# Narrow attention quads taken in pairs, part of their subtraction moved to ScalarE, and other buffers in the rope quads

## The edit

- Narrow quads, in pairs: the heads of an even and the following odd quad are accumulated in one PSUM bank (the values' tile has zeros around the eight columns and the ones, so that the two quads fill neighbouring columns), and copied, transposed and divided once for both. This comes one slot later, and after the scores and the transposes in TensorE's order.
- Narrow quads, shared subtraction: VectorE subtracts in three of the four score banks, and ScalarE adds the negated maximum in the fourth, with two calls that stand between the two halves of the preceding exponentials. Slots right after the second half of an MLP's first projection, or after an undivided one, are left out.
- A third buffer for the exponentials in narrow quads, in memory of the wide stages.
- Attention outputs of narrow layers, and what hangs on them, come one slot later, the second MLP projection of a divided MLP two slots after the first; in some places the norm's statistics wait two more slots.
- Rope quads: VectorE multiplies the cosines with ScalarE's copy in SBUF, where it read the projection in PSUM, and the bank is free after the copy.
- Rope quads: the outputs are transposed back in two tiles of 64 rows, in two banks, as plain wide quads had it.

```diff
@@ schedule
 def attention_out_slot(i):
-    return FIRST[i] + (QUADS + 1 if is_wide(i) else QUADS + 2)
+    return FIRST[i] + (QUADS + 1 if is_wide(i) else QUADS + 3)
 def down_slot(i):
-    return up_slot(i, 1) + 1
+    return up_slot(i, 1) + (2 if in_halves(i) else 1)
+def stats_slot(i):
+    at = out_slot(i)
+    return at + 2 if not is_mlp(i) and is_narrow(i) and attention(i) % 2 == 0 and at + 2 in QUAD else at
+def pair_end(n):
+    return n in NARROW_NO and QUAD[n][1] % 2 == 1
+def shared(n):
+    return n in NARROW_NO and not any(half == 1 or not in_halves(i) for i, half in ups_at(n - 1))
+PROBS_AT = {n: QUAD_NO[n] % (3 if n in NARROW_NO else 2) for n in sorted(QUAD)}
...
@@ who frees a bank
             if kind == "qk":
                 if i in ROPE_NO:
-                    return by_cos_ready, 2 * ROPE_NO[i] + key[2] + 1
+                    return unrotated_ready, 2 * ROPE_NO[i] + key[2] + 1
...
@@ ScalarE
+            def shift_last(n):
+                k = QUAD_NO[n]
+                act.wait_ge(top_ready, k + 1)
+                if k >= 2:
+                    act.wait_ge(turned_ready, k - 1)
+                for b in range(NB):
+                    last = nc.scalar.activation(shifted[k % 2][:, 3 * NB + b, :], ps[:, SCORE + 3, b * P:(b + 1) * P], ACT.Identity,
+                                                bias=top[k % 2][:, 3 * NB + b:3 * NB + b + 1])
+                last.then_inc(last_shifted_ready, 1)
...
             for n in range(START, END):
-                if n - 2 in NARROW_NO:
-                    copy_heads8(n - 2)
                 if n - 1 in QUAD:
-                    exponents(n - 1)
+                    exponents(n - 1, 0)
                 for i in back8_at(n):
                     take_back8(i)
+                if n in SHARED_NO:
+                    shift_last(n)
+                if n - 1 in QUAD:
+                    exponents(n - 1, 1)
+                if pair_end(n - 2):
+                    copy_heads8(n - 2)
...
@@ ScalarE, take_back
-                if n in PLAIN_NO:
-                    for half in range(2):
-                        dst = oT[e % 2][:, 2 * q:2 * q + 2, :].rearrange("p g (b h n) -> p h (g b) n", b=NB, n=HALF)[:, half]
-                        nc.scalar.copy(dst, ring(("back", n, half))[:, 0:W].rearrange("p (j n) -> p j n", n=HALF)
-                                       ).then_inc(oT_ready, 1)
-                else:
-                    nc.scalar.copy(oT[e % 2][:, 2 * q:2 * q + 2, :], ring(("back", n, 0)).rearrange("p (g c) -> p g c", g=2)
+                for half in range(2):
+                    dst = oT[e % 2][:, 2 * q:2 * q + 2, :].rearrange("p g (b h n) -> p h (g b) n", b=NB, n=HALF)[:, half]
+                    nc.scalar.copy(dst, ring(("back", n, half))[:, 0:W].rearrange("p (j n) -> p j n", n=HALF)
                                    ).then_inc(oT_ready, 1)
...
@@ VectorE, shift
-                nc.vector.tensor_tensor(shifted[k % 2][:].rearrange("p (h b) m -> p h b m", h=banks), score_blocks(n),
-                                        top[k % 2][:].rearrange("p (h b) -> p h b", h=banks).unsqueeze(3)
-                                        .to_broadcast([P, banks, 8 // banks, P]), ALU.subtract).then_inc(shifted_ready, 1)
+                some = 3 if n in SHARED_NO else banks
+                each = 8 // banks
+                nc.vector.tensor_tensor(shifted[k % 2][:, 0:some * each, :].rearrange("p (h b) m -> p h b m", b=each),
+                                        score_blocks(n)[:, 0:some],
+                                        top[k % 2][:, 0:some * each].rearrange("p (h b) -> p h b", b=each).unsqueeze(3)
+                                        .to_broadcast([P, some, each, P]), ALU.add).then_inc(shifted_ready, 1)
@@ VectorE, multiply_by_cos
                     nc.vector.tensor_tensor(by_cos[k % 2][:, j, :].rearrange("p (j n) -> p j n", n=P),
-                                            ring(("qk", m, j)).rearrange("p (j n) -> p j n", n=P), cos,
+                                            unrotated[k % 2][:, j, :].rearrange("p (j n) -> p j n", n=P), cos,
                                             ALU.mult).then_inc(by_cos_ready, 1)
@@ TensorE, apply_probs8
                 for b in range(NB):
-                    for r in range(4):
-                        last = mm(dst[GROUP * r:GROUP * r + GROUP, b * P:(b + 1) * P], v8[e % 2][:, b, 4 * r + q, :],
-                                  probsT[k % 2][:, NB * r + b, :], start=True, stop=True)
-                last.then_inc(heads_ready, 1)
+                    for v in range(2):
+                        cols = slice(9 - 9 * v, 9 - 9 * v + GROUP)
+                        for r in range(4):
+                            last = mm(dst[GROUP * r:GROUP * r + GROUP, b * P:(b + 1) * P], v8[e % 2][:, b, 4 * r + q - 1 + v, cols],
+                                      probsT[PROBS_AT[n - 1 + v]][:, NB * r + b, :], start=(v == 0), stop=(v == 1))
+                last.then_inc(heads_ready, 2)
@@ TensorE, turn_back
-                halves = 2 if n in PLAIN_NO else 1
-                dst = [await_place(("back", n, half)) for half in range(halves)]
+                dst = [await_place(("back", n, half)) for half in range(2)]
                 pe.wait_ge(o64_ready, k + 1)
-                N = P // halves
                 for g in range(2):
                     for b in range(NB):
-                        for half in range(halves):
-                            rows = slice(N * half, N * half + N)
-                            last = nc.tensor.transpose(dst[half][:, (NB * g + b) * N:(NB * g + b + 1) * N],
+                        for half in range(2):
+                            rows = slice(HALF * half, HALF * half + HALF)
+                            last = nc.tensor.transpose(dst[half][:, (NB * g + b) * HALF:(NB * g + b + 1) * HALF],
                                                        o64[k % 2][rows, b, g * P:(g + 1) * P], ident[rows, rows])
@@ TensorE, order of a slot
             for n in range(START, END):
                 if n - 2 in WIDE_NO:
                     apply_probs(n - 2)
-                if n - 2 in NARROW_NO:
-                    apply_probs8(n - 2)
                 if n in QUAD:
                     scores(n)
                 if n - 1 in QUAD:
                     turn(n - 1)
+                if pair_end(n - 2):
+                    apply_probs8(n - 2)
...
-                if n - 2 in NARROW_NO:
-                    turn_heads8(n - 2)
+                if pair_end(n - 3):
+                    turn_heads8(n - 3)
```

More of the change, by code:

```diff
@@ L112, in down_slot, with late_stats_at @@
 def down_slot(i):
-    return up_slot(i, 1) + 1
+    return up_slot(i, 1) + (2 if in_halves(i) else 1)
+def stats_slot(i):
+    at = out_slot(i)
+    return at + 2 if not is_mlp(i) and is_narrow(i) and attention(i) % 2 == 0 and at + 2 in QUAD else at
+def late_stats_at(n):
+    return [i for i in ATT_ITEMS if stats_slot(i) == n and out_slot(i) < n]
 def norm_slot(i):
@@ L162 @@
 HALVES_MLP = numbered(i for i in MLP_ITEMS if in_halves(i))
+PAIR_NO = numbered(n for n in sorted(QUAD) if pair_end(n))
+PROBS_AT = {n: QUAD_NO[n] % (3 if n in NARROW_NO else 2) for n in sorted(QUAD)}
+PROBS_OF = {n: max((m for m in QUAD if m < n and PROBS_AT[m] == PROBS_AT[n]), default=None) for n in QUAD}
+SHARED_NO = numbered(n for n in sorted(QUAD) if shared(n))
 OUT_ORDER = [i for n in range(START, END) for i in outs_at(n) + downs_at(n)]
 OUT_NO = numbered(OUT_ORDER)
-NORM_NO = numbered(list(range(PAIRS)) + [i + PAIRS for i in OUT_ORDER if i + PAIRS < ITEMS])
+NORM_NO = numbered(list(range(PAIRS)) + [i + PAIRS for n in range(START, END) for i in late_stats_at(n) + [
+    j for j in outs_at(n) + downs_at(n) if stats_slot(j) == n] if i + PAIRS < ITEMS])
 NORMT_NO = numbered(i for n in range(START, END) for i in norms_at(n))
@@ L181 @@
 LENT, LENT_AT, BACK_AT = (2, 3), PLAIN_SLOTS[0], PLAIN_SLOTS[-1]
-BACK_NO = numbered((n, half) for n in WIDE_SLOTS for half in range(2 if n in PLAIN_NO else 1))
+BACK_NO = numbered((n, half) for n in WIDE_SLOTS for half in range(2))
 LENGTH = {"mod": 1.2, "heads": 1.0, "heads8": 0.55, "turned": 0.3, "back8": 0.25, "ctx": 0.3, "ctx_norm": 0.3, "ctx_proj": 0.45,
@@ L229, in ring_places @@
             place(("turned", n - 1, 1))
+        if pair_end(n - 2):
+            place(("heads8", n - 2))
         for i in back8_at(n):
@@ L246, in ring_places @@
         if n - 2 in WIDE_NO:
-            for half in range(2 if n - 2 in PLAIN_NO else 1):
+            for half in range(2):
                 place(("back", n - 2, half))
-        if n - 2 in NARROW_NO:
-            place(("o8", n - 2))
+        if pair_end(n - 3):
+            place(("o8", n - 3))
         for i, part in wide_v_at(n):
@@ L374, in build @@
         shifted = several("shifted", 2, [P, 8, P])
-        probsT = several("probsT", 2, [P, 8, P])
+        probsT = several("probsT", 2, [P, 8, P]) + [qk[2][:].rearrange("p i c -> p (i c)").rearrange("p (j n) -> p j n", n=P)]
```

(76 more changed lines are left out.)

13 lines of the change are left out of this document (5 added, 8 removed).

## What the kernel has to compute

```python
def _attn(q, k, v):                      # heads split out: (b, h, n, d)
    scores = einsum('bhnd,bhmd->bhnm', q, k) * HD ** (-0.5)
    p = softmax(scores, axis=-1)
    return einsum('bhnm,bhmd->bhnd', p, v)

def _rope(x, sin, cos):                  # layer 1, on q and k
    xe, xo = x[..., ::2], x[..., 1::2]
    return interleave(xe * cos - xo * sin, xe * sin + xo * cos)

# each sublayer: x = x + f(modulate(layernorm(x)))
# f: self-attention, cross-attention, MLP (GELU; layer 2 has a gated one)
```

## Where the time went without the edit

| what | value |
| --- | --- |
| time before, median of 3 runs | 806.52 us (805.45 to 808.38) |
| the profiled execution: its own time, its span | 809.5 us, 807.7 us |
| busy: TensorE, VectorE, ScalarE, GpSimd | 736.1, 505.6, 426.5, 341.9 us |
| chain that ended last, by engine | TensorE 79%, VectorE 9%, ScalarE 6%, issue 5% |
| maxima, VectorE, line 894 | 128 times, 156.7 us |
| subtractions, VectorE, line 904 | 128 times, 156.7 us |
| exponentials, ScalarE, line 682 | 256 times, 139.0 us |

### One profiled run, no edit

How to read it: one execution, slowest core, us unless ns; L and a number is a source line. 1 busy time by engine, 2 the same in 40 slices (tenths; PEclk the granted TensorE clock), 3 DMA queues, 4 the chain that set the end, 5 groups by cost and what they waited for, 6 DMA issues and landing times.

```text
span 807.7 us, 24281 instructions
## 1 busy us (share of the span) xinstructions
PE 736.1 (91%) x10152; PEld 595.0 (74%) x10152; DVE 505.6 (63%) x884; ACT 426.5 (53%) x864; POOL 341.9 (42%) x565
## 2 busy tenths in 40 slices
PE   5988878999999999999999999999999888888865
PEld 4776656778787788788887887787888777666654
DVE  4798866574765766665545544654554758888641
ACT  2455665656444444646647445545636545555661
POOL 5255324897977877778221110111020333242211
PEclk9999998999999999999999999999999999999987
DMA  8320000000000020000020000000000000000000
GB/s 331 135 107 2 2 2 2 1 3 2 2 2 3 2 106 2 2 2 2 2 102 5 2 2 2 2 2 2 2 2 2 2 2 2 2 3 2 8 9 13
DMA packets 5676, 17.73 MB, mean 22 GB/s; under 512 B 1473, under 2 KB 3777, under 8 KB 4801
## 3 DMA queue, kind: packets, MB, share of 16 engines
q1 hardware_dynamic: 5568, 16.18, 5.4%
HBM read 15.65 MB, written 0.52 MB: 20 GB/s over the span
## 4 chain that ended last, share of the span: by engine, by line
PE 79%; DVE 9%; ACT 6%; issue 5%; POOL 1%; DMA 0%; ACTq 0%; SPq 0%; POOLq 0%; DVEq 0%
PE ps L1073 9%; PE ps L1249 9%; PE ps L1186 8%; PE ps L1097 7%; PE ps L1227 7%; PE ps L1187 7%; PE ps L1040 5%; PE ps L1122 4%; PE ps L1059 4%; PE ps L1049 4%; PE ps L1135 4%; DVE top L894 4%; DVE shifted L904 4%; PE ps L1211 3%; PE ps L1085 2%
## 5 line engine op out<-in xcount | busy, mean ns | idle before, releaser
L682 ACT ACTIVATE probsT<-ps 128x512 f32<-128x512 f32 x256 | 139.0, 594 | 260.1 <-PE ps L1097 260.0
L894 DVE TENSOR_REDUCE top<-ps 128x8 f32<-128x1024 f32 x128 | 156.7, 1224 | 46.9 <-PE ps L1040 30.7
L904 DVE TENSOR_TENSOR shifted<-ps,top 128x1024 f32<-128x1024 f32 x128 | 156.7, 1225 | 4.4
L568 POOL TENSOR_TENSOR var_eps<-mean_var,epsilon 128x2 f32<-128x2 f32 x48 | 9.4, 196 | 279.1 <-DVE mean_var L850 278.0
L970 DVE TENSOR_TENSOR xs<-ps,xs 128x256 f32<-128x256 f32 x48 | 20.4, 424 | 125.7 <-PE ps L1249 88.3
L623 POOL TENSOR_TENSOR qk<-unrotated,small_sb 128x512 f32<-128x512 f32 x64 | 80.5, 1279 | 39.9 <-ACT unrotated L778 39.9
L1097 PE MATMUL ps<-small_sb,shifted 64*128 64x64 f32 x2048 | 90.2, 228 | 0.3 <-ACT heads L673 0.2
L1097 PEld LDWEIGHTS ps<-small_sb,shifted 64*128 64x128 f32 x2048 | 76.1, 140 | 12.4 <-issue 1.2
L1073 PEld LDWEIGHTS ps<-v,probsT 128*64 128x64 f32 x2048 | 65.3, 137 | 25.5 <-issue 13.9
L1073 PE MATMUL ps<-v,probsT 128*64 128x65 f32 x2048 | 73.8, 224 | 10.5 <-issue 5.6
L638 POOL TENSOR_SCALAR unrotated<-k,small_sb,zero 128x256 f32<-128x256 f32 x64 | 34.6, 556 | 112.7 <-ACT k L795 112.7
(11 more groups left out here) (112 smaller groups left out, 1335.4 us busy)
## 6 DMA issues: line engine op xcount, KB each, us to landing
wide_w<-weights_dram SPq DMA_DIRECT2D x4, 2048.0 KB, 8.8
w_sb<-weights_dram SPq DMA_DIRECT2D x3, 512.0 KB, 12.1
wide_w<-mod_w_dram SPq DMA_DIRECT2D x1, 1408.0 KB, 9.5
small_sb<-small_dram SPq DMA_DIRECT2D x1, 1233.5 KB, 6.5
w_sb<-weights_dram SPq DMA_DIRECT2D x4, 256.0 KB, 11.2
w_sb<-weights_dram SPq DMA_DIRECT2D x1, 768.0 KB, 13.5
xs<-x_dram SPq DMA_DIRECT2D x4, 128.0 KB, 3.2
out_dram<-xs SPq DMA_DIRECT2D x4, 128.0 KB, 1.8
```

The costliest lines, as they stand in the source:

```text
L682: nc.scalar.activation(probsT[k % 2][:, :, HALF * half:HALF * half + HALF], ring(("turned", n, half)).rearrange("p (j n) -> p j n", n=HALF ...
L894: nc.vector.tensor_reduce(top[k % 2][:].rearrange("p (h b) -> p h b", h=banks), score_blocks(n), AX.X, ALU.max).then_inc(top_ready, 1)
L904: nc.vector.tensor_tensor(shifted[k % 2][:].rearrange("p (h b) m -> p h b m", h=banks), score_blocks(n), top[k % 2][:].rearrange("p (h b) ...
```

## Expected

It took VectorE's chain to bound narrow quads (3.3 us each) and TensorE the rope layer. Narrow 11, later slots -1, tiles 7 and freed bank 3 summed to 20 us less: 787 us, range 775 to 800.

## On the chip

New time over old: 1.0165, so slower.

| what | before | after |
| --- | --- | --- |
| time, median | 807.18 us (4 runs, 805.45 to 808.38) | 820.07 us (4 runs, 819.37 to 822.47) |
| ratio, 95% interval | | 1.0165 [1.0143, 1.0188]: 1.65% slower, clear of the spread of the runs, though less than 2% |
| the profiled execution, its span | 809.5, 807.7 us | 819.5, 817.7 us |

A forecast was written before the change was run, and what follows sets the result against it.

The forecast's parts named there:

- what later slots cost: Narrow layers: the slot that outputs come later costs about 1 us in all.
- what two tiles save: Rope quads: eight half transposes take 0.36 us, four full ones 0.60; 0.24 us for each of 32 quads, 7 us.
- The cosines from SBUF: Rope layer: freeing the bank at the copy removes waits such as 0.76 us on the cosine product; 3 us less.
- the mechanism that was forecast: Narrow quads: VectorE's subtraction in three banks takes 0.31 us less; 56 of 64 share, 17 us at most, 11 counted.
- The rival that the forecast named: Narrow: ScalarE's part 0.8 us after VectorE's; 56 quads lose 0.5 us net, 28 us; time 824 us; chance of slower 0.11.

## Review

### Why the prediction was wrong

The forecast was 20 us less, 787 us, with a range up to 800 us; measured was 820.07 us against 807.18 us, 12.9 us more. Two steps failed: what later slots cost, and what two tiles save.

- **The main cause: the change put the norms into later slots, and the handover from the first narrow layer to the rope layer pays for it.** The forecast gave about 1 us for attention outputs one slot later and nothing for the second MLP projection one slot later. The traces show 10.8 us more from slot 26 to 36, 8.8 us of them in slot 33 (18.4 against 9.6 us; a slot is counted from the start of its quad's row maximum to the start of the next). The second MLP projection of a pair now ends one slot ahead of the projections that need the norm of its result. That norm runs on GpSimd, and GpSimd, which took its work in the program's order, had a rotation (of a rope quad's queries and keys) of 4.9 us ahead of it that had itself begun late, behind another rotation and another norm. The statistics were there at 158.53, the norm began at 163.02, and TensorE stood for 5.29 us before it could transpose the normed rows. With that one norm put ahead of one rotation, nothing else changed, the kernel took 815.06 us, 5.0 us less; with the MLP projection one slot earlier it took 813.78 us, 6.3 us less. With the later slots alone put on the kernel before, it took 823.09 us, 16 us more, some of it through waits that the whole change avoids.
- **The wait cost more than its length.** Behind it the granted clock averaged 0.77 over 9.3 us, where the steady rope layer has 1.00, and projections started 0.85 us apart per pair where 0.43 us is usual: a part of it ran at the lower of TensorE's two levels (1.2 and 2.4 GHz), after TensorE had been busy 0.41 of 5.7 us. In the run with the norm first the granted clock was 1.00 in that place.
- **The second cause: the rope outputs in two tiles, forecast at 7 us less, cost 5.8 us.** With whole tiles put back the kernel took 814.28 us, and the steady rope stretch (slots 36 to 64) 215.6 us, 4.1 us less than the change. In the traces the whole difference is 4.9 us; 1.6 us of it stand in slots 96 to 104, which the tiles do not touch, and the two tiles give 1.0 us back in the plain wide quads (234.8 us, against 235.9 us in the runs with whole tiles). The step that failed read 0.60 us for four transposes as their price. That is the time until the last one ends; the next work starts 0.44 us after the first of them where it needn't wait (306.44 to 306.88). The half tiles take 0.39 us by the same measure (313.42 to 313.81), but they start 0.53 us behind the start of the last two projections ahead of them, where whole ones start 0.43 us behind. From those projections to the next work it is 0.87 us with whole tiles and 0.92 us with half ones, so the saving of 0.24 us a quad was a loss of 0.05 us. The larger part of the 4.1 us, 2.8 us, stands in two slots where an MLP's first projection follows the transposes: 8.5 us each, against 7.1 us with whole tiles, with 1.18 us of idle on TensorE in one of them. That this is the second bank's doing is likely, but not shown. Where the bank of a projection was held until the cosine product, the two tiles cost more: the stretch took 231.8 us, against 216.8 us with one bank.
- **The cosines from SBUF, forecast at 3 us less, are a gain where they were measured, a smaller one than meant.** With whole tiles the steady rope stretch takes 215.6 us, against 216.8 us before: 1.2 us, of which 0.5 us may be of another source, since the later slots alone on the kernel before gave 216.2 us. With two tiles it is 219.7 against 231.8 us: 12.1 us. The forecast counted the freed bank and didn't see the price: the product went from 687 to 1164 ns and GpSimd's sine product from 1272 to 1667 ns. Two of each overlapped from 307.83 to 311.60, 3.77 us, about what they take one after the other undisturbed (2 x 0.69 + 2 x 1.27 = 3.9 us), as if they took turns. The Trainium skill's page SBUF — State Buffer, section Who interferes with whom, says that a VectorE instruction with two SBUF inputs contends with a GpSimd instruction that reads SBUF; the trace agrees, and with the cosines from PSUM both durations came back (686 and 1276 ns).
- **The narrow quads gave the mechanism that was forecast, at 6.7 us where 11 us were counted.** A plain slot went from 3.33 to 3.07 us, 0.26 us less where 0.31 us was forecast; the subtraction took 0.96 us and ScalarE's part 0.63 us, so VectorE still ends last. By the trace 58 of the 64 quads share the subtraction, where the forecast counted 56. Over slots 0 to 26 the gain came to 3.8 us, over 96 to 120 to 2.9 us. Where no MLP stood in the slots it came almost in full: slots 104 to 112 went from 28.2 to 26.2 us. Slots with other work gave it back: slot 9 went from 4.89 to 5.68 us, and slots 96 to 104, where the last gated MLPs run, from 46.1 to 46.6 us. The narrow parts were not run by themselves, so the 6.7 us are read from the traces alone.
- **The rival that the forecast named, ScalarE's part of the subtraction coming late in every shared quad, came true in ten of 58 quads.** In a plain slot it ends 0.3 us ahead of VectorE's, and in 48 quads it ends ahead; in ten, where a copy of an attention output stood ahead of it (slot 107, for one), it ended 0.7 us after. That did not make those slots longer: most of the ten took 3.9 us, where before the slots with such an output took 4.1 us.
- **The tail:** from slot 120 to the end the change takes 4.0 us more. The later slots alone, on the kernel before, cost 2.5 us there, so they are a part. With the MLP projection one slot earlier it took 71.9 us, which is no clear gain, as runs of the change with other edits, which do not touch the tail, took 70.8 to 72.7 us there. The rest was not isolated.
- **What stays open:** with both the earlier MLP projection and whole tiles the kernel took 812.04 us, 8.0 us under the change where the two alone add up to 12.1 us, though slot 33 (11.7 us) and the steady rope stretch (215.3 us) came back as they did alone. In the traces 1.9 us are missing, 1.6 us of them in slots that neither edit touches; the rest of the gap is unexplained. That kernel is still 0.59% [0.36%, 0.83%] slower than the one before, so the 6.7 us of the narrow quads are still outweighed, by the tail (72.7 against 68.8 us) and by slots 26 to 36 (74.4 against 68.8 us), as far as the traces tell.

### What to carry to other kernels

When a change delays a result by a slot, follow it through every in-order queue that it still has to pass, and count what stands ahead of it there: here slot 33 grew by 8.8 us, because a rotation of 4.9 us stood ahead of one small norm. Before counting a transpose or matmul as saved, take the distance from the start of the work ahead of it to the start of the work behind it, not the time until its last end: here a saving of 0.24 us read from the ends was a loss of 0.05 us. A second bank has a price of its own. A faster release of a bank is worth what the ring lacks: the same edit gave 1.2 us with one output bank and 12.1 us with two.

### What the runs showed of the hardware

- VectorE's product and GpSimd's, each with two operands in SBUF, slowed each other where they overlapped, as if they took turns: 687 to 1164 ns on the mean for VectorE's product of 128x512, 1272 to 1667 ns for GpSimd's.
- Ahead of the transposes in tiles of 64 rows that follow projections with 128 or 96 rows, TensorE's weight loads stood idle 0.33 us, 24 times in slots 40 to 64, and the transposes started 0.53 us behind the start of the last two projections, where whole ones start 0.43 us behind; ahead of transposes in the same tiles that follow scores in tiles of 32 rows, no such idle time shows. The Trainium skill's page TensorEngine Tiling (Array Packing), section Key Properties, says that a change of the tiling mode drains TensorE; the first agrees, the second does not show it, and no run here isolated it.
